# A gated feed-forward layer by Strassen-Winograd products on one core: weight sums made ahead, one product left in its bank

### What is the reference?

```python
def _L0_xattn_ref(x, context, mask, gamma, ctx_gamma, Wq, Wkv, Wout, Wff1, Wff2):
    ...
    xn = layer_norm(x, gamma)                   # x is (8, 512, 512)
    ...
    h = xn @ Wff1                               # (512, 4096)
    ff_inner = Wff2.shape[0]                    # 2048
    a, gate = (h[..., :ff_inner], h[..., ff_inner:])
    out = out + jax.nn.silu(gate) * a @ Wff2
    return out
```

### Which lines change?

On GpSimd, `make_w1(f)` is cut in two: `sum_w1(f)` makes the four sums, `low_w1(f)` the low parts. The sums of group f + 1 now stand right behind the low parts of group f, ahead of the `Wff2` block and of the row piece; before they stood behind both. Product s1_t1 (p5) is no longer copied out of its bank by ScalarE (`keep_p5` goes): VectorE adds it twice from the bank, which is free again after the second addition (`gate1_made`), and s2_t2 is multiplied before s1_t1, so that p5's bank is the one that comes fourth.

```diff
-PRODUCTS = ("a11_b11", "a12_b21", "s1_t1", "s2_t2", "s4_b22", "s3_t3", "a22_t4")
+PRODUCTS = ("a11_b11", "a12_b21", "s2_t2", "s1_t1", "s4_b22", "s3_t3", "a22_t4")
...
-        bank_read = [p1_kept, a0_made, p5_kept, u2_made, a1_made, u3_made, gate0_made]
+        bank_read = [p1_kept, a0_made, u2_made, gate1_made, a1_made, u3_made, gate0_made]
...
-            def keep_p5(n):
-                act.wait_ge(product[S1_T1], seven(n))
-                nc.scalar.copy(gate1[n % 2][:, :], up_bank(n, S1_T1)[:, :]).then_inc(p5_kept, 1)
-
             def group(n, pending):
...
-                if n >= PLAIN:
-                    keep_p5(n)
...
-            def make_w1(f):
+            def sum_w1(f):
...
                 tt(s4, a12, s2, ALU.subtract).then_inc(s_made, 1)
+
+            def low_w1(f):
+                raw, (hi, lo) = raw_of(f), [w1[ring(f)][:, part] for part in range(2)]
+                flat = lambda t: t.rearrange("p i n -> p (i n)")
                 if f >= PLAIN:
                     pool.wait_ge(a_hi, a_hi_count(f))
...
-            make_w1(2)
+            sum_w1(2)
+            low_w1(2)
+            sum_w1(0)
             make_w2(0)
-            make_w1(0)
-            make_w1(1)
+            low_w1(0)
+            sum_w1(1)
+            low_w1(1)
+            sum_w1(3)
             make_w2(1)
             for f in range(3, FFQ):
-                make_w1(f)
+                low_w1(f)
+                if f + 1 < FFQ:
+                    sum_w1(f + 1)
                 make_w2(f - 1)
                 if 0 <= f - 6 < PIECES:
                     make_piece(1, f - 6)
...
             def make_others(n):
-                running, p5, a1 = gate0[n % 2][:, :], gate1[n % 2][:, :], second[n % 2][:, :]
+                running, a1 = gate0[n % 2][:, :], second[n % 2][:, :]
+                p5 = up_bank(n, S1_T1)[:, :]
                 dve.wait_ge(product[S2_T2], seven(n))
                 v.tensor_tensor(running, up_bank(n, S2_T2)[:, :], running, ALU.add).then_inc(u2_made, 1)
                 v.drain()
-                dve.wait_ge(p5_kept, seven(n))
-                v.tensor_tensor(a1, running, p5, ALU.add)
+                dve.wait_ge(product[S1_T1], seven(n))
+                v.tensor_tensor(a1, p5, running, ALU.add)
                 v.drain()
...
-                v.tensor_tensor(p5, running, p5, ALU.add).then_inc(gate1_made, 1)
+                v.tensor_tensor(gate1[n % 2][:, :], p5, running, ALU.add).then_inc(gate1_made, 1)
```

More of the change, by code:

```diff
@@ L1010 @@
 FFQ = 16
-PRODUCTS = ("a11_b11", "a12_b21", "s1_t1", "s2_t2", "s4_b22", "s3_t3", "a22_t4")
-A11_B11, A12_B21, S1_T1, S2_T2, S4_B22, S3_T3, A22_T4 = range(7)
+PRODUCTS = ("a11_b11", "a12_b21", "s2_t2", "s1_t1", "s4_b22", "s3_t3", "a22_t4")
+A11_B11, A12_B21, S2_T2, S1_T1, S4_B22, S3_T3, A22_T4 = range(7)
 def wff1_block(I, f):
@@ L1041, in feed_forward @@
             slots[name] = mem.sbuf(f"ff_{name}", [P, 2, 2, S], F32R)
-        factor = [slots[n] for n in ("b11", "b21", "t1", "t2", "b22", "t3", "t4")]
+        factor = [slots[n] for n in ("b11", "b21", "t2", "t1", "b22", "t3", "t4")]
         b12 = slots["b12"]
@@ L1072, in feed_forward @@
         sums_made, sums_hi, sums_lo = (mem.sem(f"ff_first_t_{n}") for n in ("made", "hi", "lo"))
-        p1_kept, p5_kept, gate0_done, gate1_done, u_hi = (mem.sem(f"ff_{n}") for n in ("p1_kept", "p5_kept", "gate0_done", "gate1_done", "u_hi"))
+        p1_kept, gate0_done, gate1_done, u_hi = (mem.sem(f"ff_{n}") for n in ("p1_kept", "gate0_done", "gate1_done", "u_hi"))
         a0_made, u2_made, a1_made, u3_made, gate0_made, gate1_made, u_made, u_lo = (
             mem.sem(f"ff_{n}") for n in ("a0_made", "u2_made", "a1_made", "u3_made", "gate0_made", "gate1_made", "u_made", "u_lo"))
-        bank_read = [p1_kept, a0_made, p5_kept, u2_made, a1_made, u3_made, gate0_made]
+        bank_read = [p1_kept, a0_made, u2_made, gate1_made, a1_made, u3_made, gate0_made]
         down_ready, down_taken, rows_seen = (mem.sem(f"ff_{n}") for n in ("down_ready", "down_taken", "rows_seen"))
@@ L1259, in arrived @@
                 else:
-                    pe.wait_ge(sums_lo, (S1_T1, S2_T2, S3_T3, A22_T4).index(i) + 1)
+                    pe.wait_ge(sums_lo, (S2_T2, S1_T1, S3_T3, A22_T4).index(i) + 1)
             def plain_group(n):
@@ L1477, in gpsimd @@
             tt = nc.gpsimd.tensor_tensor
-            def make_w1(f):
-                raw, (hi, lo) = raw_of(f), [w1[ring(f)][:, part] for part in range(2)]
+            def sum_w1(f):
+                raw = raw_of(f)
                 a11, a12, a21_, a22 = raw[:, 0, 0:HK], raw[:, 0, HK:], raw[:, 1, 0:HK], raw[:, 1, HK:]
-                s1, s2, s4, s3 = (s_sums[:, i * HK:(i + 1) * HK] for i in range(4))
+                s2, s1, s4, s3 = (s_sums[:, i * HK:(i + 1) * HK] for i in range(4))
                 pool.wait_ge(*((raw_in[f % 2], 32 * ((f + 1) // 2)) if f else (first_raw_in, 32)))
@@ L1489, in make_w1 @@
                 tt(s4, a12, s2, ALU.subtract).then_inc(s_made, 1)
+            def low_w1(f):
+                raw, (hi, lo) = raw_of(f), [w1[ring(f)][:, part] for part in range(2)]
+                flat = lambda t: t.rearrange("p i n -> p (i n)")
                 if f >= PLAIN:
                     pool.wait_ge(a_hi, a_hi_count(f))
-                    tt(lo[:, 0:2, :].rearrange("p i n -> p (i n)"), raw[:, 0, :], plain(hi[:, 0:2, :]).rearrange("p i n -> p (i n)"), ALU.subtract)
-                    tt(lo[:, 6, :], a22, plain(hi[:, 6, :]), ALU.subtract)
+                    tt(flat(lo[:, 0:2, :]), raw[:, 0, :], flat(plain(hi[:, 0:2, :])), ALU.subtract)
+                    tt(lo[:, 6, :], raw[:, 1, HK:], plain(hi[:, 6, :]), ALU.subtract)
                 nc.gpsimd.drain()
                 pool.wait_ge(s_hi, step_of[f])
-                tt(lo[:, 2:6, :].rearrange("p i n -> p (i n)"), s_sums[:, :], plain(hi[:, 2:6, :]).rearrange("p i n -> p (i n)"), ALU.subtract).then_inc(w1_lo, 1)
+                tt(flat(lo[:, 2:6, :]), s_sums[:, :], flat(plain(hi[:, 2:6, :])), ALU.subtract).then_inc(w1_lo, 1)
                 nc.gpsimd.drain()
@@ L1639, in vector @@
             v.tensor_tensor(t_sums[:, 3, :], t_sums[:, 3, :], t_sums[:, 2, :], ALU.subtract).then_inc(sums_made, 1)
+            t_low(S2_T2, 2)
             t_low(S1_T1, 0)
-            t_low(S2_T2, 2)
             t_low(S3_T3, 1)
```

### What did one profiled run look like?

How to read it: one execution, slowest core, us unless ns; L and a number is a source line. 1 busy time by engine, 2 the same in 40 slices (tenths; PEclk the granted TensorE clock), 3 DMA queues, 4 the chain that set the end, 5 groups by cost and what they waited for, 6 DMA issues and landing times. The chain is left out here.

```text
span 2493.2 us, 29963 instructions
## 1 busy us (share of the span) xinstructions
PE 2153.7 (86%) x11425; PEld 1605.8 (64%) x11425; DVE 1377.1 (55%) x2124; ACT 712.4 (29%) x1132; POOL 606.7 (24%) x496
## 2 busy tenths in 40 slices
PE   7999999999769788999999999999897626246798
PEld 5677777776557677877888888888784202012377
DVE  7655666655257677766676667666762000000278
ACT  2544465446333232222222212222340000000231
POOL 5442444324257872131023000000230000000020
PEclk9899999999889899999999999998998768678899
DMA  4222111210177765865676576443669999999857
GB/s 150 74 90 90 68 42 71 90 68 9 57 251 254 232 203 229 315 232 198 262 272 226 191 278 236 152 156 107 262 237 394 429 433 418 432 428 428 327 216 257
DMA packets 163668, 552.54 MB, mean 222 GB/s; under 512 B 14640, under 2 KB 81744, under 8 KB 135344
## 3 DMA queue, kind: packets, MB, share of 16 engines
q1 hardware_dynamic: 154224, 491.79, 52.6%
q10 hardware_dynamic: 9312, 58.99, 5.7%
HBM read 441.68 MB, written 109.05 MB: 221 GB/s over the span
## 5 line engine op out<-in xcount | busy, mean ns | idle before, releaser
L1314 PE MATMUL ff_down<-w,u 128*128 128x512 f32 x1536 | 380.4, 405 | 45.4 <-DVE ff_x L1610 45.1
L1314 PEld LDWEIGHTS ff_down<-w,u 128*128 128x128 f32 x1536 | 297.5, 196 | 121.8 <-DVE ff_x L1610 59.5
L1250 PE MATMUL ff_up<-ff_t,w 128*128 128x512 f32 x1488 | 359.4, 390 | 10.3 <-ACT ff_gate L1391 10.3
L1250 PEld LDWEIGHTS ff_up<-ff_t,w 128*128 128x128 f32 x1488 | 280.5, 189 | 69.0 <-issue 10.7
L1250 PE MATMUL ff_up<-ff_b,w 128*128 128x512 f32 x1176 | 290.5, 392 | 15.6 <-DMA ff_b<-xnT 14.9
L1250 PEld LDWEIGHTS ff_up<-ff_b,w 128*128 128x128 f32 x1176 | 222.2, 189 | 62.7 <-issue 15.3
L1610 DVE SCALAR_TENSOR_TENSOR ff_x<-ff_down,gates,ff_x 128x512 f32<-128x512 f32 x256 | 190.8, 748 | 99.4 <-PE ff_down L1314 97.8
L2379 PE MATMUL e_down<-e_w,e_ug 128*32 128x512 f32 x480 | 77.5, 804 | 181.2 <-DMA e_w<-in_L_ffn_e_W 181.2
L2379 PEld LDWEIGHTS e_down<-e_w,e_ug 128*32 128x32 f32 x480 | 17.9, 141 | 239.0 <-DMA e_w<-in_L_ffn_e_W 190.3
L2481 DVE TENSOR_TENSOR e_u_rows<-e_turned,e_b1T 128x128 f32<-128x128 f32 x16 | 4.7, 292 | 265.3 <-PE e_turned L2370 265.3
L2051 POOL TENSOR_TENSOR yn_lo<-y,yn_hi 128x2048 fp32r<-128x2048 f32 x8 | 36.7, 4593 | 446.1 <-ACT yn_hi L2016 446.1
(11 more groups left out here) (442 smaller groups left out, 4423.3 us busy)
## 6 DMA issues: line engine op xcount, KB each, us to landing
w<-ff_w_factors SPq DMA_DIRECT2D x48, 1792.0 KB, 7.4
e_w<-in_L_ffn_e_W SPq DMA_DIRECT2D x17, 4096.0 KB, 21.5
e_wg<-in_L_ffn_e_Wg SPq DMA_DIRECT2D x16, 4096.0 KB, 30.0
e_w<-in_L_ffn_e_W ACTq DMA_DIRECT2D x13, 4096.0 KB, 50.7
ff_w_factors<-w SPq DMA_DIRECT2D x16, 1792.0 KB, 6.9
w<-ff_w_parts SPq DMA_DIRECT2D x48, 512.0 KB, 4.3
ff_b<-xnT SPq DMA_DIRECT2D x13, 1024.0 KB, 11.0
ff_t<-ff_t_factors SPq DMA_DIRECT2D x12, 1024.0 KB, 17.2
```

What stands on the lines that cost most here:

```text
L1250: last = nc.tensor.matmul(bank[:, :], a, m, start=start and c == 0, stop=stop and c == 5)
L1314: last = nc.tensor.matmul(DN[m % 2][:, :], a, w, start=c == 0, stop=c == 5)
```

### What were the times without the change?

| what | before |
|---|---|
| TensorE matmul busy over the span | 2153.7 us (86%) |
| GpSimd busy over the span | 606.7 us (24%) |
| 820 to 880 us (first pass): matmul, VectorE, ScalarE, GpSimd busy | 50.43, 40.70, 16.28, 44.83 of 60 us |
| 880 to 940 us (first pass): the same | 46.68, 43.40, 18.46, 49.41 of 60 us |
| 1120 to 1240 us (second pass): the same | 118.42, 83.15, 27.12, 10.56 of 120 us |
| granted TensorE clock in these three stretches | 0.88, 0.89, 1.00 |
| GpSimd L1492 for every second group (pieces being made): start, and wait for ScalarE L1356 before it | 839.01 (6.02), 877.86 (4.96) us |
| load of a raw `Wff2` block (ff_raw_w), issue to landing, median from 840 to 885 us | 7.2 us |
| VectorE L1586 (SBUF with SBUF), 960 to 1760 us: median, max | 0.693, 2.154 us |
| VectorE L1576 (PSUM with SBUF), the same stretch: median, max | 0.691, 0.692 us |

### Did it help?

Faster: a run takes 1.0% less time than it did.

The changed kernel takes 2463.26 us (median of 4 runs, 2459.69 to 2466.58) against 2489.43 us for the kernel before (median of 4 runs, 2486.12 to 2492.4): the ratio is 0.9895, 95% interval 0.9873 to 0.9917, or 26 us less. The forecast was 2467 us.

A forecast was written before the change was run, and what follows sets the result against it. TensorE was taken to bound the feed-forward stage, stalling for residuals in the first pass. Six periods gave 24 us, the clock about 3 us, the first stall minus 3 us: 24 us gained, 2467 us, range 2453 to 2482.

The forecast's parts named there:

- TensorE waits for residuals, behind a chain of sums, rounding and silu: Feed-forward, first pass: TensorE idles 42.9 us in all for VectorE's residuals, at most 7.1 us at a time, behind GpSimd's sums.
- Dropping ScalarE's copy gives little, ScalarE isn't the limit: Feed-forward stage: removing ScalarE's p5 copy gains little; the later passes already have 98.7% matmul busy.
- The stall falls by at least the 3.89 us: First pass, third tile of the second product: sums ahead cut the 7.14 us stall by 3.89 to nearly 7 us.
- The sum of 24 us: Whole predicted gain: 24 us for six periods, about 3 us for the clock, minus 3 us for the first stall.
- the raw `Wff2` load behind the sums: First pass: the next block, loaded behind four sums with 7.2 us to landing, may come no sooner than the gate.
- GpSimd's own work becomes the floor, 33.9 us a period: Where pieces are made: GpSimd's own work fills 33.9 us of each two groups and becomes the floor.
- The first stall waits for a raw load and hardly changes: First of the first pass's stalls: it waits for a raw load, so minus 3 us from the gain.
- The clock, about 3 us: Matmuls after a stall run at a lower granted clock, 0.88 against 1.00: 0 to 2 us a period, about 3 in all.
- p5's bank held longer, as the way to a slower kernel (2498 us): TensorE waits some 0.5 us in each of 62 groups for p5's bank, 31 us; slower by over 0.2%: chance 0.03.

### Why the time was right and the reason for it was not

Nearly all of the 26 us comes from p5 left in its bank, and about half of it from one wait inside ScalarE's program. In the first pass ScalarE copied p5 (the product s1_t1) out of its bank before it rounded the next raw weights, and so the rounding stood behind the third product of the group instead of the first. With the rounding ahead of that copy, and nothing else changed, the kernel took 2478.79 us against 2491.82 us beside it, 13.0 us less. The other half came without the copy's removal: with p5 added from its bank and a copy kept as dead work the kernel took 2481.13 us, 10.7 us less. With p5 left in its bank, and the sums where they were before, the kernel took 2466.16 us against 2491.57 us, 25.4 us less; with the sums moved ahead alone it took 2481.15 us, 10.4 us less; with both 2463.26 us, 26 us less than the 2489.43 us beside it. On top of the p5 part the sums bring nothing that these intervals can tell (0.9896 and 0.9895 of the time before); the two traces have the first pass at 242.3 us without them and 237.6 us with them, so a few us may be theirs.

**TensorE waits for residuals, behind a chain of sums, rounding and silu: right, but it was a loop.** Of the 42.9 us that the prediction gave to the first pass, 39.0 us lie in it and 4.0 us in the second. It followed the chain from GpSimd's sums to the third tile of the second product and stopped there. TensorE's next group, one product later, lets ScalarE round the next weights, GpSimd makes the low parts and the next sums from them, and those hold the next silu. In this loop every piece counted fully, wherever it stood: with p5 in its bank the rounding came 2.73 us sooner behind the group's first product (2.04 in place of 4.77 us) and GpSimd's part took 1.37 us less, 4.10 us together, and the third tile's wait fell by 4.04 us, from 7.14 to 3.10. The lines of the kernel before have it: ScalarE's rounding at 876.86, GpSimd idle for 4.96 us until it, and the copy of p5 just ahead at 876.37, itself idle for 2.13 us until its product. The Trainium skill, "PSUM — Partial Sum Buffer", section "Engine vs sequencer instructions", says that the queues of ScalarE, VectorE and GpSimd are strictly first in, first out; the trace agrees, since in all 11 groups from 755 to 960 us the rounding began 0.47 to 0.49 us behind the start of the copy.

**"Dropping ScalarE's copy gives little, ScalarE isn't the limit": the step that failed.** ScalarE was busy for 29% of the span, and its copy takes 0.59 us; but it sat in the loop with a wait for the third product. Its place alone was worth the 13.0 us above, and the copy put back as dead work took away 15 of the 25.4 us.

**The rest of the p5 part goes with VectorE's additions, through GpSimd.** Before, the last addition of the gate had both inputs in SBUF and took 0.69 us alone but 2.15 us beside GpSimd's low parts; from the bank it takes 0.69 us. The gate was ready at 854.32 us, well before its silu at 858.15, so VectorE's additions hold nothing up there directly; what enters the loop is GpSimd's part of it, from its first low part to ScalarE's rounding of the next sums: 17.67 us before and 16.3 us with p5 in the bank, with or without the dead copy. Two of its instructions that ran beside those additions, 1.18 and 1.19 us long, took 0.73 and 0.74 us. That this is all of the 10.7 us isn't shown: the order of the products changed with it. The Trainium skill, "SBUF — State Buffer", section "Who interferes with whom", says that a VectorE instruction with two SBUF inputs contends with a GpSimd instruction that reads SBUF, and one with at most one SBUF input doesn't, outside VectorE's 2-port modes; the trace agrees in both, with 0.69 to 2.23 us against 0.691 to 0.692 us in all 62 groups.

**"The stall falls by at least the 3.89 us", about 24 us for the sums: wrong in size.** The prediction counted about 4 us for each of six stalls, though the second was only 3.08 us long. It named what would hold the gain back, the raw `Wff2` load behind the sums, but priced it too low: with the sums ahead alone ScalarE stood 5.17 us for that load, the period of two groups fell from 39.5 to 36.8 us, and 10.4 us came out. The sum of 24 us met the measured 26 us by luck: the part put at little brought what the priced one didn't. The two gains don't add up either, 10.4 and 25.4 us alone but 26 us together.

**GpSimd's own work becomes the floor, 33.9 us a period: near it.** After the change the mean period is 34.2 us, and GpSimd waits only 0.16 to 1.85 us for ScalarE in a period between 826 and 894 us. The floor itself moved: without the wait of 1.85 us GpSimd's work in these two periods is 32.7 us each, and two of the four periods were 32.98 us. Splitting the `Wff2` block ahead of the sums shortened ScalarE's wait for the load from 4.49 to 3.30 us, and the time was no lower (2467.74 us). GpSimd's work was not made less to try it, so that it is the floor stays an inference.

**The first stall waits for a raw load and hardly changes: right in size.** It was 7.08 us; after, TensorE waits 5.54 us at the first tile, for the `Wff2` block behind the sums of group 3, and 0.89 and 0.65 us at later tiles, 7.08 us again. Behind it GpSimd still waits for the raw weight load (7.29 us before, 8.69 us after), but the same total in another place is chance. With that block split first, the wait was 8.38 us at the third tile and the time 2462.09 us.

**The clock, about 3 us: near it.** Of the 23.6 us of the first pass 18.3 us are TensorE's waits in the second product (39.0 to 20.7 us) and 1.0 us is the wait ahead of the first group of seven products (10.35 to 9.37 us). The other 4.3 us are what is left, almost all of it in the second product's matmuls, and go with the clock: the mean granted clock from 730 to 960 us, a mix of its two levels of 1.2 and 2.4 GHz, rose from 0.89 to 0.96.

**p5's bank held longer, as the way to a slower kernel (2498 us): no cost shows.** TensorE has no wait for the gate's last addition in the trace after the change, as the prediction argued from the three products in between.

**Left open.** The later passes became 5.5 us shorter, and TensorE's waits for residuals there fell from 4.1 to 0.2 us; the prediction, with matmul busy for 98.7% there, gave them nothing. With p5 in its bank alone they are 4.9 us shorter; with the sums ahead alone they are 2.0 us longer, and with p5 added from its bank beside a dead copy 2.0 us shorter. So most of it needs the copy gone; why isn't shown.

### What carries over to other kernels?

When a stall repeats with the same length in every period (here 7.14 us, four times), follow its chain backwards past the first engine until it meets itself; a wait in that loop can cost its full length each period, also on an engine that is busy for 29% of the time. Look there for a small instruction that waits for something late and stands ahead of work that could start early. Moving one producer ahead helps only as far as the next wait of the same engine, so ask what is loaded or made behind the moved work.

### What did the runs show of the hardware?

An addition of 128x512 float32 on VectorE took 0.69 us with one input in PSUM, in all 62 groups after the change (0.691 to 0.692 us), while the same addition with both inputs in SBUF took 0.69 to 2.23 us, longest while GpSimd ran beside it. The delay is mutual: a GpSimd subtraction of 128x256 took 1.18 us beside VectorE's other such addition and 0.73 us once that addition read PSUM, and GpSimd's part of a period was 1.4 us shorter.
